# Shared expert, last 64 columns of gate and up: five passes into one 64-row product against three passes into a 128-row product whose halves are added

## The diff under test

For the last tile (m = FM = 7), a new weight tile `s_we` holds the rounded columns (64) beside their rests (64). Three passes replace five: rounded tokens against all 128 columns, their rests against the first 64, and the other 64 input values against all 128. ScalarE copies the lower half of the product to SBUF, VectorE adds the upper half to it, and the silu and the multiplication then read this sum instead of PSUM. The order of ScalarE and VectorE around the last tile changes with it, in the loop and, in the same manner, in the blocks outside it.

```diff
...
+        s_we = keep("s_we", [128, 2, 4 * LAST], F32R)
...
+        s_ends = s_inter[FM % 2][2 * LAST:4 * LAST, :]
...
                 def s_silu(o, width, m, alone=False):
-                    act.wait_ge(sg_mm, SM * o + m + 1)
+                    if m < FM:
+                        act.wait_ge(sg_mm, FM * o + m + 1)
+                    else:
+                        act.wait_ge(s_ends_ready, o + 1)
                     if alone == PACKED and m < FM:
                         act.wait_ge(su_mm, FM * o + m + 1)
                     wait(act, s_inter_ready, SM * o + m - 1)
                     r = 128 if m < FM else LAST
-                    act.activation(s_gate[m % 2][0:r, 0:width], up_banks(m, alone)[0][0:r, 0:width],
+                    gate_in = up_banks(m, alone)[0] if m < FM else s_ends
+                    own = slice(0, 128) if m < FM else slice(3 * LAST, 4 * LAST)
+                    act.activation(s_gate[m % 2][own, 0:width], gate_in[0:r, 0:width],
                                    ACT.Silu).then_inc(s_gate_ready, 1)
+
+                def s_ends_part(o, width, alone=False):
+
+                    act.wait_ge(s_ends_mm, o + 1)
+                    act.wait_ge(s_lo_ready, SM * o + FM - 1)
+                    act.activation(s_ends[:, 0:width], up_banks(FM, alone)[0][2 * LAST:4 * LAST, 0:width],
+                                   ACT.Copy).then_inc(s_ends_half, 1)
...
                 def s_alone(o, so_far, width, tiles, stores):
                     s_silu(o, width, 0, True)
-                    for m in range(1, SM):
+                    for m in range(1, FM):
                         s_silu(o, width, m, True)
                         s_hi_part(o, width, m - 1)
-                    s_hi_part(o, width, SM - 1)
+                    s_ends_part(o, width, True)
+                    s_hi_part(o, width, FM - 1)
+                    s_silu(o, width, FM, True)
+                    s_hi_part(o, width, FM)
...
+                act.wait_ge(s_lo_set, 2 * PIECES)
+                act.activation(s_we[:, :, 0:2 * LAST], s_hi[:, :, FM * 128:FM * 128 + 2 * LAST], ACT.Copy)
+                act.activation(s_we[:, :, 2 * LAST:4 * LAST], s_lo[:, :, FM * 128:FM * 128 + 2 * LAST],
+                               ACT.Copy).then_inc(s_we_set, 1)
...
                     silu(j, 1, 2)
-                    s_silu(o, WIDTH, 7)
+                    s_ends_part(o, WIDTH)
                     inter_part(j, 1, 0)
                     s_hi_part(o, WIDTH, 6)
+                    s_silu(o, WIDTH, 7)
+                    silu(j, 1, 3)
                     s_hi_part(o, WIDTH, 7)
-                    silu(j, 1, 3)
...
                     gate_bank, up_bank = up_banks(m, alone)
-                    if m < FM:
-                        products = ((m * 128, 128, gate_bank, sg_mm), (UP + m * 128, 128, up_bank, su_mm))
-                    else:
-                        products = ((m * 128, 2 * LAST, gate_bank, sg_mm),)
-                    for col, r, ps, done in products:
-                        cols = slice(col, col + r)
+                    if m == FM:
+
+                        pe.wait_ge(s_we_set, 1)
+                        pe.matmul(gate_bank[:, 0:width], s_we[:, 0, :], data[0], start=True, stop=False)
+                        pe.matmul(gate_bank[0:2 * LAST, 0:width], s_we[:, 0, 0:2 * LAST], data[1], start=False, stop=False)
+                        pe.matmul(gate_bank[:, 0:width], s_we[:, 1, :], data[2], start=False, stop=True).then_inc(s_ends_mm, 1)
+                        return
+                    for col, ps, done in ((m * 128, gate_bank, sg_mm), (UP + m * 128, up_bank, su_mm)):
+                        cols = slice(col, col + 128)
                         passes = ((data[0], s_hi[:, 0, cols]), (data[0], s_lo[:, 0, cols]), (data[1], s_hi[:, 0, cols]),
                                   (data[2], s_hi[:, 1, cols]), (data[2], s_lo[:, 1, cols]))
                         for i, (x, w) in enumerate(passes):
-                            mm = pe.matmul(ps[0:r, 0:width], w, x, start=i == 0, stop=i == 4)
+                            mm = pe.matmul(ps[:, 0:width], w, x, start=i == 0, stop=i == 4)
                         mm.then_inc(done, 1)
...
+                def s_ends_sum(o, width, alone=False):
+
+                    dve.wait_ge(s_ends_half, o + 1)
+                    dve.tensor_tensor(s_ends[:, 0:width], up_banks(FM, alone)[0][0:2 * LAST, 0:width], s_ends[:, 0:width],
+                                      ALU.add).then_inc(s_ends_ready, 1)
...
                     r = 128 if m < FM else LAST
-                    gate_bank, up_bank = up_banks(m, alone)
-                    up = up_bank[:, 0:width] if m < FM else gate_bank[LAST:2 * LAST, 0:width]
-                    dve.tensor_tensor(s_inter[m % 2][0:r, 0:width], s_gate[m % 2][0:r, 0:width], up,
+                    own = slice(0, 128) if m < FM else slice(3 * LAST, 4 * LAST)
+                    up = up_banks(m, alone)[1][:, 0:width] if m < FM else s_ends[LAST:2 * LAST, 0:width]
+                    dve.tensor_tensor(s_inter[m % 2][0:r, 0:width], s_gate[m % 2][own, 0:width], up,
                                       ALU.mult).then_inc(s_inter_ready, 1)
...
                 def s_alone(o, width, tiles):
                     s_mul(o, width, 0, True)
-                    for m in range(1, SM):
+                    for m in range(1, FM):
                         s_mul(o, width, m, True)
                         s_lo_part(o, width, m - 1)
-                    s_lo_part(o, width, SM - 1)
+                    s_ends_sum(o, width, True)
+                    s_lo_part(o, width, FM - 1)
+                    s_mul(o, width, FM, True)
+                    s_lo_part(o, width, FM)
...
                     gated(j, 1, 2)
-                    s_mul(o, WIDTH, 7)
+                    s_ends_sum(o, WIDTH)
                     inter_low(j, 1, 0)
                     s_lo_part(o, WIDTH, 6)
+                    s_mul(o, WIDTH, 7)
                     s_lo_part(o, WIDTH, 7)
                     gated(j, 1, 3)
...
```

More of the change, by code:

```diff
@@ L394, in build @@
         s_lo_set = sem("s_lo_set")
+        s_we_set = sem("s_we_set")
         sd_hi_set = sem("sd_hi_set")
@@ L455, in build @@
         added = sem("added")
+        s_ends_half = sem("s_ends_half")
+        s_ends_ready = sem("s_ends_ready")
         s_end_ready = sem("s_end_ready")
@@ L460, in build @@
         sg_mm = sem("sg_mm")
+        s_ends_mm = sem("s_ends_mm")
         su_mm = sem("su_mm")
@@ L1024, in _ @@
                 s_hi_part(0, width, 5)
+                s_ends_part(0, width, PACKED)
+                s_hi_part(0, width, 6)
                 s_silu(0, width, 7, PACKED)
-                s_hi_part(0, width, 6)
                 s_silu(1, AHEAD[1][1], 0, ALONE)
@@ L1038, in _ @@
                 weights(last)
-                for m in range(3, SM):
+                for m in range(3, FM):
                     s_silu(1, width, m, ALONE)
                     s_hi_part(1, width, m - 1)
-                s_hi_part(1, width, SM - 1)
+                s_ends_part(1, width, ALONE)
+                s_hi_part(1, width, FM - 1)
+                s_silu(1, width, FM, ALONE)
+                s_hi_part(1, width, FM)
                 act.wait_ge(h1_out, 32 * B)
@@ L1059, in _ @@
                 pairs = load_pairs(act, act_n)
-                for m in range(2, SM):
+                for m in range(2, FM):
                     s_silu(2, width, m, ALONE)
                     s_hi_part(2, width, m - 1)
-                s_hi_part(2, width, SM - 1)
+                s_ends_part(2, width, ALONE)
+                s_hi_part(2, width, FM - 1)
+                s_silu(2, width, FM, ALONE)
+                s_hi_part(2, width, FM)
                 first_k = load_first(act, act_n)
@@ L1890, in _ @@
                 s_lo_part(0, width, 5)
+                s_ends_sum(0, width, PACKED)
+                s_lo_part(0, width, 6)
                 s_mul(0, width, 7, PACKED)
-                s_lo_part(0, width, 6)
                 s_mul(1, AHEAD[1][1], 0, ALONE)
@@ L1938, in _ @@
                 slot_tokens(0, 0)
+                s_ends_sum(1, width, ALONE)
+                s_lo_part(1, width, 6)
                 s_mul(1, width, 7, ALONE)
-                s_lo_part(1, width, 6)
                 s_lo_part(1, width, 7)
@@ L1955, in _ @@
                 for m in range(2, SM):
+                    if m == FM:
+                        s_ends_sum(2, width, ALONE)
                     s_mul(2, width, m, ALONE)
```

## The computation

```python
# x: (T, 192), T = 5200; Wsg, Wsu: (192, 928); Wsd: (928, 192)
shared = jax.nn.silu(x @ Wsg) * (x @ Wsu) @ Wsd
return (routed + shared).reshape(B, S, H)
```

## The kernel as it stood

| | |
|---|---|
| time, median of 3 runs | 664.65 us (663.22 to 665.5) |
| profiled execution, own time | not recorded apart from its span |
| profiled execution, span | 664.2 us |
| TensorE busy (PE) | 648.6 us, 98% |
| TensorE weight loads (PEld, overlap PE) | 618.0 us, 93% |
| VectorE busy (DVE) | 507.6 us, 76% |
| ScalarE busy (ACT) | 367.5 us, 55% |
| granted TensorE clock, mean | 1.000 |

### Profiler output for the unedited kernel

How to read it: one execution, slowest core, us unless ns; L and a number is a source line. 1 busy time by engine, 2 the same in 40 slices (tenths; PEclk the granted TensorE clock), 3 DMA queues, 4 the chain that set the end, 5 groups by cost and what they waited for, 6 DMA issues and landing times.

```text
span 664.2 us, 17345 instructions
## 1 busy us (share of the span) xinstructions
PE 648.6 (98%) x4837; PEld 618.0 (93%) x4838; DVE 507.6 (76%) x1552; ACT 367.5 (55%) x877; POOL 228.6 (34%) x324
## 2 busy tenths in 40 slices
PE   8999999999999999989999999999999999999997
PEld 7899899998889888879999999999999999999996
DVE  2568888888888888585878787878787878787863
ACT  1466566565566566454646464646464646464642
POOL 3223334433433310122343444343434443434340
PEclk9999999999999999999999999999999999999999
DMA  8365444535544222622546353545454545454542
GB/s 237 118 203 151 145 147 137 156 120 154 165 138 142 95 84 64 177 48 43 124 83 142 80 142 79 134 88 131 93 119 105 116 108 112 112 110 114 106 117 54
DMA packets 75188, 79.54 MB, mean 120 GB/s; under 512 B 6505, under 2 KB 67065, under 8 KB 75162
## 3 DMA queue, kind: packets, MB, share of 16 engines
q1 hardware_dynamic: 61642, 64.74, 32.8%
q0 software_dynamic: 11760, 12.31, 12.6%
q10 hardware_dynamic: 1760, 2.19, 1.2%
HBM read 51.91 MB, written 19.32 MB: 107 GB/s over the span
## 4 chain that ended last, share of the span: by engine, by line
PE 76%; DVE 9%; DMA 5%; issue 4%; ACT 2%; SPq 1%; POOL 1%; DVEq 1%; POOLq 0%; ACTq 0%
PE bank L1348 22%; PE bank L1313 12%; PE bank L1124 7%; PE bank L1365 7%; PE bank L1145 5%; PE bank L1175 4%; PE bank L1366 3%; PE bank L1327 2%; PE bank L1328 2%; PE bank L1329 2%; DMA h<-txt 2%; DMA down_w<-wdn 1%; DVE stats L1526 1%; DVE w_raw L1637 1%; PE bank L1203 1%
## 5 line engine op out<-in xcount | busy, mean ns | idle before, releaser
L1827 DVE TENSOR_TENSOR s_inter<-s_gate,bank 128x384 f32<-128x384 f32 (+1 forms) x112 | 60.2, 538 | 43.9 <-PE bank L1348 35.4
L1365 PE MATMUL bank<-s_dn,s_in_hi 128*128 128x384 f32 (+1 forms) x287 | 87.5, 366 | 1.0 <-DVE s_in_lo L1835 1.0
L962 ACT ACTIVATE s_gate<-bank 128x384 f32<-128x384 f32 (+1 forms) x112 | 53.2, 477 | 57.7 <-PE bank L1348 52.0
L762 POOL DMA_INDIRECT result<-y_rows,put_idx x40 | 64.1, 1602 | 54.3 <-DVE y_rows L1814 38.7
L1348 PE MATMUL bank<-all_hiA,s_hi 128*128 (+4 forms) x210 | 73.8, 351 | 2.3 <-DVE s_inter L1827 2.3
L1366 PE MATMUL bank<-s_dn,s_in_lo 128*128 128x192 f32 (+1 forms) x287 | 72.1, 251 | 0.0
L835 ACT ACTIVATE y<-h,shift,rstd 128x192 f32<-128x192 f32 (+2 forms) x96 | 45.6, 538 | 45.3 <-POOL shift L684 43.9
L1348 PE MATMUL bank<-all_B,s_lo 128*128 (+4 forms) x210 | 70.1, 334 | 0.0
L1348 PE MATMUL bank<-all_B,s_hi 128*128 (+4 forms) x210 | 70.1, 334 | 0.0
L1348 PE MATMUL bank<-all_loA,s_hi 128*128 (+4 forms) x210 | 69.9, 333 | 0.0
L1348 PE MATMUL bank<-all_hiA,s_lo 128*128 (+4 forms) x210 | 69.8, 333 | 0.0
(11 more groups left out here) (236 smaller groups left out, 2121.0 us busy)
## 6 DMA issues: line engine op xcount, KB each, us to landing
raw_gu<-wgu SPq DMA_DIRECT2D x22, 464.0 KB, 3.7
raw_gu<-wgu SPq DMA_DIRECT2D x44, 232.0 KB, 5.2
patches<-xp SPq DMA_DIRECT2D x14, 588.0 KB, 4.5
down_w<-wdn SPq DMA_DIRECT2D x22, 348.0 KB
result<-s_rows POOLq DMA_DIRECT2D x12, 288.0 KB
result<-h SPq DMA_DIRECT2D x16, 192.0 KB
yw_rows<-y SPq DMA_DIRECT2D x16, 192.0 KB
all_hiA<-y_hiA SPq DMA_DIRECT2D x16, 162.5 KB, 2.6
```

Of the source, the lines that this page charges most:

```text
L762: pool.indirect_dma_start(acc[:, :], bass.IndirectOffsetOnAxis(ap=put_idx[:, h:h + 1], axis=0), y_rows[:, h, :], None, compute_op=ALU.add) ...
L962: act.activation(s_gate[m % 2][0:r, 0:width], up_banks(m, alone)[0][0:r, 0:width], ACT.Silu).then_inc(s_gate_ready, 1)
L1365: pe.matmul(bank[0:r, 0:2 * D], s_in_hi[:, m, rows], s_dn[:, m, :], start=m == 0, stop=False)
L1827: dve.tensor_tensor(s_inter[m % 2][0:r, 0:width], s_gate[m % 2][0:r, 0:width], up, ALU.mult).then_inc(s_inter_ready, 1)
```

## Measured

The edit cost 2.4% of the run time.

The kernel takes longer: 680.8 us, median of 4 runs (677.29 to 682.75), against 664.18 us, median of 4 runs before. The ratio is 1.0236, with a 95% interval of 1.0213 to 1.026. The profiled execution took 682.75 us, its span is 680.9 us, and the mean granted clock of TensorE in it is 0.990. In the four runs that clock was 0.990, 0.992, 1.000 and 0.995, and the run at 1.000 is the fastest, 677.29 us.

The account below looks back on a forecast made before the run. TensorE was taken to bound the loop, busy 98% of the span. 664.65 + 7 (loop) + 3 (three other blocks) - 0.3 (first block) gave about 674.3 us, shaded to 673.5 us, range 668 to 677.5 us.

Parts of the forecast that it names:

- +7 us in the loop: Ten loop bodies: a stall of 1.05 us less 0.35 us given back, +0.7 us per body, ten times.
- The dropped passes give back 0.35 us in a block: Last tile on TensorE: dropping two of five passes saves 0.35 us per block, 4.9 us over 14, if nothing waits.
- Two more links, ScalarE's copy and VectorE's sum, make TensorE wait, and the new order lengthens the wait to 1.05 us: Loop, last tile to `s_last` load: links of 0.48 + 0.55 us stall TensorE at least 0.5 us, with the order 1.05.
- The first block has other work behind the tile and gains at most 0.3 us: First block: other work stands behind the last tile, so it gains at most 0.3 us, entered as -0.3 us.
- Three lone blocks lose 1 us each: Three blocks outside the loop, already waiting for `s_last`: both links come on top, about 1 us each, +3 us.
- The range up to 677.5 us: Whole kernel: upper end of the predicted range 668 to 677.5 us; slower by over 0.3% had chance 0.86.

## Review

### Why the prediction was right in direction and too small

The main cause is the wait that was forecast. In each of the ten loop bodies TensorE now waits for the rest of the last 32 columns: a body grew from 33.38 to 34.33 us, together 9.4 of the 16.7 us by which the span of the profiled execution grew. With the change in the loop alone, the kernel took 674.42 us against 665.12 us before.

The forecast added up +7 us in the loop, +3 us in three other blocks and -0.3 us in the first block; its sum of 674.3 us was lowered to 673.5 us without a reason. Measured are +9.4, +5.05 and +1.17 us, and another 1.13 us passed before the first block began. The loop's term was too small, the first block's had the wrong sign, and the blocks outside the loop were added up at a fixed clock.

- **The dropped passes give back 0.35 us in a block.** Right in kind, somewhat too large. The three passes take 0.59 us to the next product's start (434.84 to 435.43), the five took 0.88 us (426.02 to 426.90), so they give back 0.29 us. A kernel with the three passes but without the copy, the sum and the new order (it leaves out the lower half of the product) took 33.08 us in a body, 0.31 us less than before, and 662.0 us in all, 0.5% less than before.
- **Two more links, ScalarE's copy and VectorE's sum, make TensorE wait, and the new order lengthens the wait to 1.05 us.** Right, and mis-sized. From the end of the last tile to the load of its weights it took 4.01 us instead of 2.75 us, 1.26 us more. On TensorE, from the last tile 6 matmul to the `s_last` product it took 1.27 us (438.35 to 439.62) where such a step took 0.09 us: 1.18 us lost, and another 0.08 us on the product itself, as its weights were no longer loaded ahead. Less 0.29 us for the passes this makes about +0.97 us in the body looked at and +0.94 us on average, where the forecast had +0.70 us: 9.4 us instead of 7 us. Both reasons for it hold: with three passes, copy and sum alone lengthened a body by 0.82 us, and the new order alone by 0.55 us.
- **The first block has other work behind the tile and gains at most 0.3 us.** This step failed. Its first `s_last` product came 31.19 us behind the block's first product instead of 30.02 us, after a wait of 1.0 us. ScalarE began the last rounding 0.70 us after its input was done (258.36 to 259.06), as it had work for the next block and for the routing to do first, and VectorE began the last rest 0.53 us after that rounding. With the three passes alone it was 30.02 us and with the new order added 30.01 us: the passes gain nothing here, and the copy and the sum cost the 1.17 us.
- **Three lone blocks lose 1 us each** (the second, the third and the one at the end, where nothing stands between the last tile and the product that begins `s_down`). This step failed as well, because it held the clock fixed. The second block took 4.00 us more, the third 0.34 us less and the end block 1.39 us more. Of the second block's 4.00 us, 1.34 us had been lost when its first `s_last` product started, behind waits of 1.23 and 1.25 us that stand 0.5 us apart; this is near the forecast. The other 2.66 us came behind that product: TensorE's granted clock stood at 1.2 GHz for 6.8 us, and from the first to the third `s_last` product the block took 7.20 us instead of 4.54 us. With these two waits filled by idle products the clock stayed at 2.4 GHz and the same part took 4.44 us. The Trainium skill, page "TensorE: Matmul & The Clock Gate", Part 1, says that the throttled state is the default and that activity releases the throttle; the traces agree, as the filled waits show. In the third block TensorE did wait 1.19 us for tile 6's rest, but its waits add up to 1.87 us against 1.85 us before, when it had waited 1.13 us for VectorE early in the block; why that wait was gone was not tried out.
- **The range up to 677.5 us.** The one run of the changed kernel at a mean clock of 1.000 took 677.29 us, just inside; the others, at 0.990 to 0.995, took 679.89 to 682.75 us. So the larger cost of the loop (2.4 us) and of the first block (1.5 us) used up the range's upper part, and the clock carried the median out of it.

What stays open: how much idle time the clock bears was not tried out, nor why it stayed up in the one run of four with a mean clock of 1.000. In the profiled run the clock also stood at its lower level from about 15 to 18.5 us, behind a 1.9 us wait for patch data and long before the first block. The kernel with three passes alone shows such a stretch near 15 us too, and seven of thirteen runs of the kernel before had a mean clock of 0.997, so it is not counted as the change's. The end block's fall, at 670.4 to 673.9 us, comes behind waits of 0.65 and 1.26 us, as in the two other traces with the copy and the sum in that block, but no run filled those, and it cost little: from its first to its third `s_last` product this block took 6.16 us against 6.18 us before, where TensorE had waited 1.3 us for data from memory.

### What to carry to other kernels

Passes saved on the engine that sets the pace are worth something only while the engines behind them keep their distance: compare the end of the longest chain with the moment at which its result is needed. Here, in the loop, 0.15 us stood between them, and two links of 0.5 us each, which took as long for 32 or 64 rows as for 128, went past it at once. When a link has to be added, look also at which unrelated work stands ahead of it in the same engine's order. And where waits come close together, count a fall of the clock as a cost of its own; in one block here it was 2.7 us of 4.0 us.

### What the runs showed of the hardware

- VectorE's length went by columns and not by rows: its sum of 64 x 384, its product of 32 x 384 and its rest of 128 x 384 all took 0.55 us, and with 208 columns all three took 0.37 us. The Trainium skill, page "VectorE: DVE Perf Modes", in the section on the TRN2 errata, gives (N + 151) / 0.96 ns for a float32 addition of two tensors, an estimate of 0.557 us at N = 384; the trace agrees.
- A single wait of 1.0 us in each 34 us of dense products left the clock at 2.4 GHz in all ten bodies (1.00 from 300 to 640 us in the kernel with the change in the loop only), and so did a single one of 1.19 us in the third block. Two waits of 1.2 us with 0.5 us between them stood ahead of its fall in the second block, in both traces that have them; one run of four of each of these kernels kept a mean clock of 1.000.
- Where the `s_last` weights were loaded only at the end of a wait, their product recorded 0.35 us instead of 0.28 us, and the next one started 0.19 us behind it instead of 0.11 us.
